# Cross attention: the maxima subtracted by four 32-row products for two key blocks

### Which function is being tuned?

```python
qh = (q @ Wq).reshape(B, N, 16, 64).transpose(0, 2, 1, 3)
kh = (kv @ Wk).reshape(B, M, 16, 64).transpose(0, 2, 1, 3)
vh = (kv @ Wv).reshape(B, M, 16, 64).transpose(0, 2, 1, 3)
scores = jnp.einsum('bhnd,bhmd->bhnm', qh, kh) * 64 ** -0.5
attn = jax.nn.softmax(scores, axis=-1)
out = jnp.einsum('bhnm,bhmd->bhnd', attn, vh)
out = out.transpose(0, 2, 1, 3).reshape(B, N, 1024) @ Wo + bo
```

### What does the change do?

`nm` holds the joined maxima twice, in blocks of 32 columns, so that after the transpose the rows 0, 32, 64 and 96 of `m_row` hold head 0, head 1, head 0, head 1. `pick` is one in those four rows. `shift` is called once for two key blocks, after both are scored, and issues four products of 32 rows, one for each of the four banks. The counts of the semaphores follow.

```diff
-        nm = sx("nm", [P, QB, 2, XD], F32)
+        nm = sx("nm", [P, QB, 2, 2, 32], F32)
...
-            for rows in ROWS:
-                pool.memset(pick0[rows.start:rows.start + 1], 1.0).then_inc(pick_ok, 1)
-            pool.wait_ge(pick_ok, 5)
+            for row in range(0, P, 32):
+                pool.memset(pick0[row:row + 1], 1.0).then_inc(pick_ok, 1)
+            pool.wait_ge(pick_ok, 7)
...
-                dve.tensor_tensor(nm[:, :, :, 0].rearrange("p q h -> p h q"), nmx[:, 0], nmx[:, 1], ALU.min).then_inc(nm_ok, 1)
+                for r in range(2):
+                    dve.tensor_tensor(nm[:, :, r, :, 0].rearrange("p q h -> p h q"), nmx[:, 0], nmx[:, 1], ALU.min)\
+                        .then_inc(nm_ok, 1)
...
-                pe.wait_ge(nm_ok, unit + 1)
+                pe.wait_ge(nm_ok, unit * 2 + 2)
...
-                                      nm[:, qb].rearrange("p h d -> p (h d)"), ident[:])
+                                      nm[:, qb].rearrange("p r h d -> p (r h d)"), ident[:])
...
-                for h, rows in enumerate(ROWS):
-                    pe.matmul(banks[:, S_BANK + 2 * (kb % 2) + h], pick[rows, :], m_row[rows, :], start=False, stop=True)\
-                        .then_inc(st_ps, 1)
+                for i in range(4):
+                    rows = slice(32 * i, 32 * i + 32)
+                    pe.matmul(banks[:, S_BANK + i], pick[rows, :], m_row[rows, :], start=False, stop=True).then_inc(st_ps, 1)
...
                     score(unit, b, 1)
                     shift(unit, 0)
-                    shift(unit, 1)
...
                     for kb in (2, 3):
                         score(unit, b, kb)
-                        shift(unit, kb)
+                    shift(unit, 2)
```

More of the change, by code:

```diff
@@ L1605, in pe_pair @@
                         score(unit, b, kb)
-                        shift(unit, kb)
+                    shift(unit, 4)
                     if more:
@@ L1621, in pe_pair @@
                         score(unit, b, kb)
-                        shift(unit, kb)
+                    shift(unit, 6)
                     if more:
@@ L1670, in _ @@
             k_job(0, 1, 0)
-            pe.wait_ge(pick_ok, 6)
+            pe.wait_ge(pick_ok, 8)
             pe_pair(0, first=True)
```

### Where does the old version spend its time?

How to read it: one execution, slowest core, us unless ns; L and a number is a source line. 1 busy time by engine, 2 the same in 40 slices (tenths; PEclk the granted TensorE clock), 3 DMA queues, 4 the chain that set the end, 5 groups by cost and what they waited for, 6 DMA issues and landing times. The chain is left out here.

```text
span 937.8 us, 15647 instructions
## 1 busy us (share of the span) xinstructions
PE 855.5 (91%) x5244; PEld 570.1 (61%) x5244; DVE 553.7 (59%) x911; ACT 382.7 (41%) x592; POOL 514.1 (55%) x427
## 2 busy tenths in 40 slices
PE   3398987899999999999999989788999999999997
PEld 3255555555555555555555545766777777777775
DVE  5458678455665665555665663477555555555554
ACT  2366663444454445444444445442222222222222
POOL 2245454667777787777777777722334334334330
PEclk9789997999999999999999999999999999999999
DMA  4000000000000000000000000201111111111101
GB/s 158 0 2 1 0 0 23 1 18 0 2 17 0 17 0 17 0 17 0 0 0 0 0 1 1 70 35 34 36 48 50 34 50 50 34 50 50 34 34 45
DMA packets 10922, 21.79 MB, mean 23 GB/s; under 512 B 2480, under 2 KB 5296, under 8 KB 10672
## 3 DMA queue, kind: packets, MB, share of 16 engines
q1 hardware_dynamic: 10896, 21.45, 7.1%
HBM read 20.40 MB, written 1.05 MB: 23 GB/s over the span
## 5 line engine op out<-in xcount | busy, mean ns | idle before, releaser
L544 POOL TENSOR_TENSOR acc<-acc,pT 128x1024 f32<-128x1024 f32 x96 | 228.6, 2382 | 29.6 <-ACT pT L781 19.9
L1148 DVE TENSOR_REDUCE nmx<-banks 128x1 f32<-128x512 f32 x256 | 164.5, 686 | 134.8 <-PE banks L1503 134.7
L781 ACT ACTIVATE pT<-banks 128x1024 f32<-128x1024 f32 x128 | 124.8, 1025 | 94.4 <-PE banks L1540 89.1
L608 POOL CAST wf_h<-wf_raw 128x512 fp32r<-128x512 f32 x64 | 44.5, 695 | 180.0 <-PE banks L1787 119.3
L1551 PE MATMUL banks<-pT,v_f 128*64 128x512 f32 x512 | 123.8, 605 | 0.0
L1825 PE MATMUL banks<-nT_h,wf_h 128*128 128x512 f32 x272 | 118.8, 437 | 1.7 <-DVE hid L1284 1.7
L1827 PE MATMUL banks<-nT_h,wf_l 128*128 128x512 f32 x272 | 107.5, 395 | 0.0
L1826 PE MATMUL banks<-nT_l,wf_h 128*128 128x512 f32 x272 | 106.5, 391 | 0.0
L1289 DVE TENSOR_TENSOR hid_l<-hid,hid_h 128x512 fp32r<-128x512 f32 x68 | 67.2, 988 | 47.5 <-ACT hid_h L901 47.5
L901 ACT ACTIVATE hid_h<-hid 128x512 fp32r<-128x512 f32 x68 | 43.0, 632 | 123.6 <-DVE hid L1287 111.8
L1278 DVE TENSOR_TENSOR gc<-banks,sg 128x512 f32<-128x512 f32 x64 | 44.3, 692 | 68.9 <-ACT sg L897 66.6
(11 more groups left out here) (239 smaller groups left out, 1752.4 us busy)
## 6 DMA issues: line engine op xcount, KB each, us to landing
wf_raw<-wf_dram SPq DMA_DIRECT2D x34, 384.0 KB, 3.0
wraw<-wx_dram SPq DMA_DIRECT2D x8, 384.0 KB, 3.0
x_sb<-x_dram SPq DMA_DIRECT2D x2, 512.0 KB, 4.2
ctxT<-ctxT_dram SPq DMA_DIRECT2D x1, 1024.0 KB, 7.1
out_dram<-y_out SPq DMA_DIRECT2D x4, 256.0 KB, 2.5
sel<-sel_dram SPq DMA_DIRECT2D x1, 768.0 KB, 6.1
wqkv<-wqkv_dram SPq DMA_DIRECT2D x1, 384.0 KB, 6.4
wp<-wp_dram SPq DMA_DIRECT2D x1, 256.0 KB, 6.6
```

Of the source, the lines that this page charges most:

```text
L544: pool.tensor_tensor(dst, left, this, ALU.add).then_inc(add_ok, 1)
L781: act.activation(pT[:, kb].rearrange("p h t -> p (h t)"), banks[:, r:r + 2].rearrange("p h t -> p (h t)"), ACT.Exp).then_inc(ex_ok, 1)
L1148: dve.tensor_reduce(nmx[:, s // QB, h, s % QB:s % QB + 1], banks[:, bank + h], AX.X, ALU.max, negate=True)\
```

### How fast was the old version?

| | |
|---|---|
| time, median of 3 runs | 941.85 us (939.5 to 943.93) |
| profiled execution | 939.88 us, span 937.8 us |
| TensorE (PE) busy | 855.5 us, 91% |
| VectorE (DVE) busy | 553.7 us, 59% |
| GpSimd (POOL) busy | 514.1 us, 55% |
| ScalarE (ACT) busy | 382.7 us, 41% |
| `shift` products (L1540) | 256, mean 392 ns |

### Faster or slower?

New time over old: 1.0209, so slower.

The changed kernel takes 961.96 us (median of 4, 960.41 to 965.2) against 942.89 us before (median of 4 of the same comparison): a ratio of 1.0209, 95% interval 1.0165 to 1.0253, so 19.1 us slower. The profiled execution took 962.79 us, its span is 961.0 us.

A forecast was written before the change was run, and what follows sets the result against it. The prediction took TensorE to bound the cross attention, through what it issues and one wait per unit. Its terms, -14.7 + 12.8 + 2, summed to about 0, so it forecast 942 us, range 928 to 956.

The forecast's parts named there:

- four 32-row products run side by side in 0.23 us: Cross attention on TensorE: two key blocks' maximum products need 0.23 us instead of 0.46.
- The 14.7 us less of streaming: Maximum products in cross attention: 16 units x 4 groups, 64 x 0.23 = 14.7 us less.
- The way to a slower kernel that the prediction named, two at a time: 32-row loads or products run as two pairs, nothing saved: +15 us, 957 us; slower by over 0.5% had chance 0.28.
- each switch between 64 and 32 rows costs 0.10 us: Tile changes on both sides of the 32-row products: 2 x 64 x 0.10 = 12.8 us more.
- the later exponentials cost nothing, because ScalarE is 41% busy: First exponential released 0.9 us later in three of four groups: no cost, results needed only after other products.
- a second joining costs 2 us: VectorE joins the maxima twice per unit, TensorE's transposes wait: 0.1 to 0.17 us each, about 2 us more.
- the saving is streaming and is given back in switches: Cross attention on TensorE: 14.7 us saved in streaming, 12.8 us returned in tile switches; sum about 0.

### Why was the prediction wrong?

The forecast was 942 us, no change, with a range of 928 to 956. The kernel took 961.96 us, 19.1 us more than before. The main cause is the change of the array's tile, from 64 rows to 32 and back, around the 32-row products. TensorE's transposes wait in each unit for the joining, VectorE's small instruction that puts the two halves of the maxima together. With the joining rewritten so that GpSimd no longer held it up, a unit still took 27.10 us against 26.38 before, 0.72 us more or 11.5 us in 16 units, and the kernel 953.8 us against 943.5. The second cause is the later order of the products that add the maxima. It alone, with the 64-row products of before, took 950.8 us against 943.5, 7.3 us more, and 0.42 us more in a unit. The two differences of the totals make 17.6 of 19.1 us.

Two steps failed, and it took both to leave the range. The forecast with the measured price of the switches alone would have been about 955 us, with the measured price of the order alone about 949 us, and with both 962 us.

**That four 32-row products run side by side in 0.23 us: right.** Issued twice, the second four lengthened their stretch from 0.44 to 0.67 us, and a unit by 0.94 us for its four groups. The 14.7 us less of streaming are real. The way to a slower kernel that the prediction named, two at a time, is not what happened, though its 957 us came nearest.

**That each switch between 64 and 32 rows costs 0.10 us: this is the first of the two steps that failed.** It took the late start of the first product in the new tile as the whole price. But the product behind it starts 0.10 us late as well. The trace of the kernel before shows this at its change from 64 to 128 rows:

```profile
380.31 0.40 PE L1503 MATMUL banks<-k_h,q_h 64*128 64x512 f32 x2
380.64 0.50 PE L1825 MATMUL banks<-ctx_h,wx_h 128*128 128x512 f32 x1
380.97 0.39 PE L1826 MATMUL banks<-ctx_l,wx_h 128*128 128x512 f32 x1
381.20 0.39 PE L1827 MATMUL banks<-ctx_h,wx_l 128*128 128x512 f32 x1
```

The 128-row products start 0.33 us behind the 64-row pair, the next one again 0.33 us behind them, and only the third is back at 0.23 us. A switch has both halves: 0.08 to 0.10 us by which the first product in the new tile starts late, and 0.10 us by which the one behind it does, where the first load was not taken ahead. With one of a unit's switches taken out by order alone, the distance from the last score product of the first group to the next job fell from 1.23 to 1.02 us and the unit from 27.10 to 26.88 us. So a group of two key blocks saves 0.23 us and pays two switches of 0.2 us: 0.16 us more in the last group (2.34 us instead of 2.18 from its first score product to the next job), taken for three of the four, and 0.21 in the first (1.23 us instead of 1.02 from the last score product to the next job). That is 0.69 us per unit or 11 us in 16, near the 0.72 us of the periods. The Trainium skill, page TensorEngine Tiling (Array Packing), section Key Properties, says that changing the tiling mode, and not just the tile, drains TensorE. The trace agrees: between products of one mode the distance was 0.23 us, and at a change of mode the next product started 0.08 us later than that.

**That the later exponentials cost nothing, because ScalarE is 41% busy: this is the second.** It looked at ScalarE and at TensorE's use of its results, not at GpSimd, which adds the exponentials up in steps of 2.4 us. The last two adds of a unit start when their exponential is there, and so start 0.73 us later against the joining (4.29 us ahead of it instead of 5.02). Before, the last add ended 0.10 us ahead of the joining. After, it ended 0.63 us behind the joining's start, and the joining, 0.17 us of work, lasted until then; TensorE's transposes waited 1.29 us instead of 0.82, 23.6 us in all instead of 15.1. With the joining written as a reduction over one input the add still lay over it, but it took 0.17 us, the wait fell to 14.7 us and the kernel from 962.0 to 953.8 us. The Trainium skill, page SBUF — State Buffer, section Who interferes with whom, says that a VectorE instruction with two SBUF inputs contends with a GpSimd instruction that reads SBUF, while one with at most one such input, outside the modes that use two ports, does not. These runs agree on both: 0.52 to 0.73 us with two inputs in all units but the first and the last, and 0.17 us with one, under the same add.

The last unit adds to this. Before, TensorE waited 2.78 us for its joining, and behind that wait its granted clock fell to a mean of 0.59 for 4 us; after the change it waited 3.60 us and the clock was 0.50 for 5 us. With the reduction it waited 1.70 us and the clock stayed at 1.00. From this joining to the last products that add the maxima it took 17.8, 19.4 and 15.0 us. The 953.8 us therefore contain a gain of 2.8 us against the kernel before, and understate what the switches cost.

**That a second joining costs 2 us: a little too much.** Two reductions took 0.25 us where one instruction takes 0.17 undisturbed, and TensorE waited 0.80 us for them in a usual unit, against 0.72 where the single joining was undisturbed. At 0.08 us a unit the second instruction costs about 1 us in all.

**That the saving is streaming and is given back in switches: right in kind.** The sum was -14.7 + 12.8 + 2. Measured, it is -14.7 + 25.6 for 128 switches at 0.2 us + about 1 for the second joining + 7.3 for the late order, about 19 us.

### What carries over to other kernels?

Price a change of tile twice, once for the start that comes late and once for the load that nothing hides: read both from the distances between starts, up to the product at which they are back at 0.23 us. That suggests that small products packed more tightly pay only where enough of them stand together, which no run tried; four 32-row products alone between 64-row work saved 0.23 us and paid 0.4.

When a result is released later, follow every engine that reads it to the end of its chain, above all an engine with long instructions such as 2.4 us adds. An instruction with two SBUF inputs on the path of the busiest engine should not stand where GpSimd may be in the middle of one; here the same work over a single input kept its 0.17 us.

### What was not expected of the hardware?

- A joining of 8 elements per partition, 0.17 us alone, took 0.52 to 0.73 us under a GpSimd add in most units, and 2.07 us in the last one, where it ended with the add. As a reduction it never took more than 0.175 us.
- Four loads of 128 columns in four row groups took 0.19 us together, as long as one alone, and the four products 0.50 us.
- The clock granted to TensorE in the first 165 us, which no experiment changes, differed from execution to execution, from 0.83 to 0.89 in the mean, and the first product that adds the maxima started between 170.4 and 179.0 us. Differences of 2 or 3 us are therefore better read from the period of a unit than from the totals.
- One wait of 2.78 us in the last unit was followed by a granted clock of 0.59 over 4 us, one of 3.60 us by 0.50 over 5 us, and one of 1.70 us by no fall. So these waits cost more than their own length.
